# Scatters before the wait for the scatter-adds, a later weight load, and a row buffer for the last tile

**Profile.** The page is one execution under the profiler, slowest core; times in us unless marked ns, Lnnn a source line. Parts: engine busy times, 40 slices in busy tenths (PEclk is TensorE's granted clock), DMA queues, the critical chain, the costliest instruction groups (busy, mean ns, idle before and its releaser), DMA issues.

```text
span 1087.5 us, 25592 instructions
## 1 busy us (share of the span) xinstructions
PE 1038.7 (96%) x7495; PEld 901.4 (83%) x7495; DVE 849.7 (78%) x2758; ACT 558.1 (51%) x1271; POOL 568.0 (52%) x633
## 2 busy tenths in 40 slices
PE   4999999999999999888999999999999999999994
PEld 4577776566666666787999999999999999999994
DVE  7899994999999999965677686776776776776663
ACT  4788885455455454534454454454544544544442
POOL 5333333448888887656544445445445444444343
PEclk9999999999999999998999999999999999999998
DMA  5100000011111113333432333224323323322221
GB/s 155 45 1 0 0 0 1 10 33 40 57 53 38 57 54 95 93 81 69 93 51 50 79 46 88 45 41 93 51 50 73 51 49 74 51 30 31 31 29 15
DMA packets 76434, 54.43 MB, mean 50 GB/s; under 512 B 7924, under 2 KB 70600, under 8 KB 76360
## 3 DMA queue, kind: packets, MB, share of 16 engines
q0 software_dynamic: 26176, 26.89, 14.6%
q1 hardware_dynamic: 50184, 26.66, 9.0%
HBM read 26.90 MB, written 26.62 MB: 49 GB/s over the span
## 4 chain that ended last, share of the span: by engine, by line
PE 80%; DVE 7%; issue 3%; ACT 3%; DMA 3%; POOL 2%; SPq 1%; DVEq 0%; POOLq 0%; ACTq 0%
PE ps L1304 11%; PE ps L1306 11%; PE ps L1305 11%; PE ps L1216 9%; PE ps L1169 4%; PE ps L1120 4%; PE ps L1329 3%; PE ps L1296 3%; PE ps L1331 3%; PE ps L1330 3%; PE ps L1297 3%; PE ps L1298 3%; PE ps L1204 2%; PE ps L1133 2%; PE ps L1077 2%
## 5 line engine op out<-in xcount | busy, mean ns | idle before, releaser
L1304 PE MATMUL ps<-g1h,wh 128*128 128x256 f32 x1072 | 314.5, 293 | 2.7 <-ACT region L1018 2.0
L1306 PE MATMUL ps<-g1h,wl 128*128 128x256 f32 x1072 | 302.4, 282 | 0.0
L1305 PE MATMUL ps<-g1l,wh 128*128 128x256 f32 x1072 | 302.0, 282 | 0.0
L792 POOL DMA_INDIRECT out_dram<-region,ids_cur x134 | 213.1, 1590 | 149.4 <-DVE region L1727 114.2
L1304 PEld LDWEIGHTS ps<-g1h,wh 128*128 128x128 f32 x1072 | 202.4, 189 | 4.2 <-issue 2.5
L1305 PEld LDWEIGHTS ps<-g1l,wh 128*128 128x128 f32 x1072 | 202.9, 189 | 0.0
L1306 PEld LDWEIGHTS ps<-g1h,wl 128*128 128x128 f32 x1072 | 202.3, 189 | 0.0
L745 POOL DMA_INDIRECT dispatched<-xrow,idx x128 | 131.3, 1026 | 50.4 <-issue 32.1
L1023 ACT ACTIVATE region<-ps,ebias 128x256 f32<-128x256 f32 x67 | 31.9, 476 | 239.9 <-PE ps L1331 239.9
L1012 ACT ACTIVATE region<-ps,ebias 128x256 f32<-128x256 f32 x268 | 112.9, 475 | 68.6 <-PE ps L1298 68.4
L1216 PE MATMUL ps<-region,tri 128*128 128x512 f32 x256 | 122.0, 599 | 2.0 <-DVE region L1522 1.5
(11 more groups left out here) (213 smaller groups left out, 2376.7 us busy)
## 6 DMA issues: line engine op xcount, KB each, us to landing
region<-dispatched SPq DMA_DIRECT2D x67, 132.0 KB
wraw<-in_L_ffn_W_dram POOLq DMA_DIRECT2D x24, 256.0 KB
dispatched<-padrow SPq DMA_DIRECT2D x36, 132.0 KB
xres<-in_L_attn_x_dram SPq DMA_DIRECT2D x16, 256.0 KB, 2.9
out_dram<-xres SPq DMA_DIRECT2D x16, 256.0 KB, 2.4
wraw<-in_L_ffn_W_dram POOLq DMA_DIRECT2D x6, 512.0 KB, 4.2
out_dram<-region,ids_cur POOLq DMA_INDIRECT x134, 3.3
dispatched<-xrow,idx POOLq DMA_INDIRECT x128, 2.3
```

Source lines behind the costliest of these rows:

```text
L792: pool.indirect_dma_start(out=out, out_offset=bass.IndirectOffsetOnAxis(ap=ids_cur[:, s:s + 1], axis=0), in_=yout[:, s, :], in_offset=None ...
L1304: pe.matmul(bank, wh[p][:, at2:at2 + P], g1h[:, k, :], start=(k == 0), stop=False)
L1305: pe.matmul(bank, wh[p][:, at2:at2 + P], g1l[:, k, :], start=False, stop=False)
L1306: last = pe.matmul(bank, wl[p][:, at2:at2 + P], g1h[:, k, :], start=False, stop=(k == EC - 1))
```

**Starting point.**

| what | value |
|---|---|
| median of 3 (lowest, highest) | 1091.43 us (1087.53, 1091.9) |
| profiled execution: time, its span | 1089.14 us, 1087.5 us |
| PE busy, whole span | 1038.7 us (96%) |
| PE busy in 480 to 500 us / 500 to 520 / 520 to 540 / 560 to 600 | 19.20 of 20 / 14.75 of 20 / 18.74 of 20 / 40.00 of 40 |
| POOL busy | 568.0 us (52%) |
| scatter-add (L792): one on POOL, issue to landing | about 1.6 us, 3.3 us |
| dispatch scatter (L745): one on POOL, issue to landing | about 1.0 us, 2.3 us |
| POOL idle ahead of the copy to `ids_cur` (L783), for adds to land | 130.1 us, 66 times |

**Reference program.**

```
x = x + mixer(layernorm(x)); x = x + binary_ffn(layernorm(x)); x = x + causal_kv_attention(layernorm(x))
# last layer, on n = layernorm(x), x of 16 x 512 rows of 128 floats
def _expert_mlp(x, W1, b1, W2, b2, W3, b3):
    h = gelu(x @ W1 + b1); h = gelu(h @ W2 + b2)        # 128 -> 512 -> 512
    return h @ W3 + b3                                    # 512 -> 128
scores = n @ expert_tokens.T
_, topk_idx = lax.top_k(scores, 2)
for i in range(8):
    w = mean(topk_idx == i, axis=-1, keepdims=True)
    outputs = outputs + _expert_mlp(n, W1[i], ...) * w
x = x + outputs
```

**Modification.** In the first three tiles the four dispatch scatters go between the two scatter-adds and the copy to `ids_cur`, where they followed both id copies. The third expert's weights are loaded behind `add_rows(5)` in place of `add_rows(4)`. For the last tile, its row numbers go to a buffer of their own (`ids_last`), ahead of the adds of the tile before it, and its result rows to `yout_last`, so that VectorE writes them without a wait for `m_cur`.

```diff
+        ids_last = sb("ids_last", [P, S], I32)
+        yout_last, at = carve(at, S, D)
...
+            def keep_last_ids(g):
+                wait_apart(pool, consts, (m_mid, g + 1))
+                pool.tensor_copy(ids_last[:, :], ids_mid[:, :]).then_inc(m_cur, 1)
...
-            def add_rows(g, ahead):
+            def add_rows(g, ahead, between=None):
                 if ahead == 2:
                     copy_ids(g + 2)
+                if ahead == 1:
+                    keep_last_ids(g + 1)
+                ids_of, rows_of = (ids_last, yout_last) if ahead == 0 else (ids_cur, yout)
                 wait_apart(pool, consts, (m_y, g + 1), (m_cur, g + 1))
                 for s in range(S):
                     pool.indirect_dma_start(
-                        out=out, out_offset=bass.IndirectOffsetOnAxis(ap=ids_cur[:, s:s + 1], axis=0),
-                        in_=yout[:, s, :], in_offset=None, compute_op=ALU.add).then_inc(m_added, 16)
-                if ahead >= 1:
+                        out=out, out_offset=bass.IndirectOffsetOnAxis(ap=ids_of[:, s:s + 1], axis=0),
+                        in_=rows_of[:, s, :], in_offset=None, compute_op=ALU.add).then_inc(m_added, 16)
+                if between is not None:
+                    between()
+                if ahead == 2:
                     shift_to_cur(g + 1)
-                if ahead == 2:
                     shift_to_mid(g + 2)
...
-            add_rows(0, 2)
-            scatter(B - 2, 0, range(4, 8))
-            add_rows(1, 2)
-            scatter(B - 1, 2, range(0, 4))
-            add_rows(2, 2)
-            scatter(B - 1, 2, range(4, 8))
-            for t in range(3, FULL - 1):
+            add_rows(0, 2, lambda: scatter(B - 2, 0, range(4, 8)))
+            add_rows(1, 2, lambda: scatter(B - 1, 2, range(0, 4)))
+            add_rows(2, 2, lambda: scatter(B - 1, 2, range(4, 8)))
+            for t in range(3, FULL):
                 add_rows(t, 2)
             pool.wait_ge(w_split, 2 * PIECES)
...
-            with pool.Fori(FULL - 1, count(pool, TILES_OF, 0)) as t:
+            with pool.Fori(FULL, count(pool, TILES_OF, 0)) as t:
...
-            def copy_rows(g):
+            def copy_rows(g, to=yout):
                 dve.wait_ge(m_yback, g + 1)
-                dve.wait_ge(m_cur, g + 1)
-                dve.tensor_copy(yout, ...).then_inc(m_y, 1)
+                if to is yout:
+                    dve.wait_ge(m_cur, g + 1)
+                dve.tensor_copy(to, ...).then_inc(m_y, 1)
...
-            copy_rows(final)
+            copy_rows(final, yout_last)
```

More of the change, by code:

```diff
@@ L848, in _ @@
                 add_rows(first + t, 2)
-            add_rows(count(pool, BEFORE_LAST_OF, NE - 1), 1)
-            add_rows(count(pool, LAST_OF, NE - 1), 0)
+            before_last, final = count(pool, BEFORE_LAST_OF, NE - 1), count(pool, LAST_OF, NE - 1)
+            add_rows(before_last, 1)
+            add_rows(final, 0)
         @block.scalar
@@ L1722, in split2 @@
                 split_hidden(g, range(EC), m_g2, g2f, g2h, g2l, m_h2, m_s2)
-            def copy_rows(g):
+            def copy_rows(g, to=yout):
                 dve.wait_ge(m_yback, g + 1)
-                dve.wait_ge(m_cur, g + 1)
-                dve.tensor_copy(yout, l3_ps[:, :].rearrange("p (s d) -> p s d", d=D)).then_inc(m_y, 1)
+                if to is yout:
+                    dve.wait_ge(m_cur, g + 1)
+                dve.tensor_copy(to, l3_ps[:, :].rearrange("p (s d) -> p s d", d=D)).then_inc(m_y, 1)
             def tile(h, prev, p, nxt, splits, enters):
```

**Effect.** New time over old: 0.9922, so faster.

| kernel | median, us | lowest to highest | runs |
|---|---|---|---|
| before | 1092.01 | 1087.53 to 1093.87 | 10 |
| changed | 1083.12 | 1080.74 to 1086.64 | 10 |

The ratio is 0.9922, with a 95% interval from 0.9906 to 0.9937: 0.8% faster, 8.9 us by the medians, 8.5 us by the ratio. The two profiled executions have spans of 1087.5 and 1078.9 us, 8.6 us apart.

A forecast was written before the change was run, and what follows sets the result against it. TensorE was taken as the bound, never idle from 560 us on. Gains of 5.0 + 1.4 - 0.4 = 6.0 us at the opening, zero for weights and 1.5 at the end gave 7.5, taken as 7: 1084.5 us, range 1081.5 to 1089.5.

The forecast's parts named there:

- The pause before tile 6: Opening: with the scatters moved into GpSimd's waits, TensorE's 5.01 us wait for tile 6's load goes, worth 5.0 us.
- The clock behind the pause: Behind tile 6's pause: fifteen matmuls at 0.21 us instead of 0.12, about 1.4 us to regain.
- The price on VectorE: Ids of tiles 1 and 3 reach their buffer about 0.4 us later; in-order VectorE holds TensorE up by as much.
- The later weights: Third expert's weights one tile later: tile 9 is delayed about as much as tile 8 was, so zero gain.
- The end: After the last transposes, VectorE's copy no longer waits for `ids_cur` until 1075.77: 1.5 us gained.
- The sum: Whole kernel: 6.0 us net at the opening, zero for the weights, 1.5 us at the end: 7.5 us.
- The shading: Whole kernel: the summed gain of 7.5 us was taken as 7.
- the landing of tile 6: Opening: tile 6's load lands near 508 us, just as TensorE wants it at 508.8, with little room.
- The way to a slower kernel: First three tiles: scatters outlast waits by 2.6 us per tile, VectorE passes it on; 7.8 lost, about 1097.5 us; slower 0.03.

**Why the prediction was right.**

**The main cause.** The kernel became 8.9 us faster (1092.01 to 1083.12 us) mainly because a TensorE pause of 5.01 us in front of tile 6 of the leading expert went away, and with it about 1.6 us of work at half speed behind it. That tile's load waits until every dispatch scatter has landed, and the last four scatters were held on GpSimd behind waits for scatter-adds that they don't depend on. With the scatters moved alone the kernel took 1083.66 us, against 1089.79 us of the kernel before timed beside it, a ratio of 0.9935, or 7.1 us.

VectorE splits the input of each tile once, and the distances from one tile's split to the next measure the pipeline below. Tiles are counted from 0.

**The pause before tile 6: predicted 5.0 us, measured 5.01 us.** TensorE's wait of 5.01 us is gone. From tile 5's split to tile 6's it was 14.97 us before and 9.96 after, also 5.01 us less, since 0.16 us of slow transposes and 0.16 us of waiting for VectorE, both below, cancel. The last scatter was forecast near 502 us in place of 507.82; it came at 501.15. Of that, 0.74 us is a lead that the changed kernel's execution had before the change could act, so the scatter itself came where it was forecast. The forecast had the tile land near 508 us, 0.8 us before TensorE wants it, and this was too tight: SyncE issued the load at 504.51 us, 3.36 us behind the last scatter where it was 3.72 us before. If it takes the 2.19 us of the kernel before, it lands near 506.7 us, an estimate, 1.6 us ahead of the transposes at 508.33.

**The clock behind the pause: predicted 1.4 us, measured 1.6 us.** From tile 6's split to tile 7's it was 10.55 us before and 9.08 after, 1.47 us less. The forecast counted these matmuls alone; tile 6's own transposes, ahead of the split, ran slow too, 0.69 us in place of 0.38, and from their start to the split it was 1.14 us before and 0.98 after, 0.16 us less. Before, the granted clock stood at 0.50, 1.2 GHz of 2.4, in 514 to 516 us; in the changed kernel it was 1.00 through 500 to 520 us. This is a second price of the pause, and it appears in no row as a wait: it is read from a matmul distance of 0.21 instead of 0.12 us in the chain of work that ended last. The Trainium skill, in "TensorE: Matmul & The Clock Gate", section "What's actually happening", says that the clock has only these two levels. The trace agrees where a window holds no change of level (0.50 in 514 to 516 us, 1.00 in 520 to 540); a value between them, such as 0.83 over 500 to 520 us, fits a mean over both.

**The price on VectorE: predicted 0.4 us, measured about 0.3 us.** VectorE's row copy waits for the row numbers in `ids_cur`, and these now come behind four scatters. It costs 0.15 us from tile 2 to 5 (33.56 to 33.71 us) and 0.16 us more ahead of the next second layer (TensorE waits 0.39 us there where it waited 0.23). With only the last group of scatters moved the same link cost 2.82 us: the row numbers came at 505.89 us, the split that TensorE needs came behind them, and only 2.5 us were won by the ratio, where all three groups won 7.1. So this price is small because the first two groups moved as well; they let the third tile's adds start at 493.35 us, as soon as that tile's rows were there (493.9 forecast).

**The later weights: predicted zero, and no gain was found.** Before, tile 8 waited 1.26 us for its load behind the weights; after, tile 9 waited 1.49 us. From tile 7 to 9 it was 19.45 us before and 19.54 after. With the weights put back in the changed kernel it took 1082.74 us, and tile 8 waited 2.11 us. The same place gave 0.7 us with the scatters moved alone, so the wait varies from profile to profile by more than the move could be seen to change. In every profile the load behind the weights was issued 3.1 to 3.2 us ahead of TensorE's need and landed 3.88 to 5.33 us behind its issue, against 2.19 us for tile 6's load in the kernel before, and some 2.2 us for tile 8's in the changed kernel, ahead of the weights: the wait is what this time to land has over 3.1 us. Why it differs by 1.5 us from profile to profile stays open.

**The end: predicted 1.5 us, measured 1.48 us.** The last row copy no longer waits for the adds of the tile before. With the last tile's buffers alone the kernel took 1088.73 us against 1089.79 us, ratio 0.9989 (0.9977 to 1.0002): too small to be clear in the time, plain in the trace, where the last tile's adds start 1.65 us behind its last transposes in place of 3.14. The wait that went away had guarded only the buffers: both tiles are of one expert, whose lists name a real row once, so the two tiles' adds don't meet on one. That matters, since the Trainium skill, in "DMA: Bandwidth & Descriptors", section "Rules for kernel authors", says that an accumulating DMA beside another access to the same bytes can lose a write, and to wait for the earlier one. No run here shows such a loss.

**The sum.** 7.5 us was forecast, shaded to 7. In the traces it is 5.01 for the pause, 1.63 for the clock and 1.48 for the end, less 0.31 on VectorE and 0.09 for the weights: 7.7 us. The medians give 8.9 us and the ratio 8.5 us, and the spans of the two traces differ by 8.55 us, of which 0.74 us were there before the change could act: that the measured gain is over 8 us is in part the luck of the executions. The shading was not called for, and the landing of tile 6 had 1.6 us of room, not 0.8; the term that was off most is the clock, by 0.2 us. The way to a slower kernel that the forecast named, scatters that outlast the waits they fill and hold VectorE, was a real mechanism: moving only the last group showed it at work, in a kernel that was still 2.5 us faster than before.

**What to carry to other kernels.**

On an in-order queue, look at what stands behind each wait and doesn't need it; independent work moved into the wait is free up to the wait's length, and beyond it as far as the readers of what is now written later can spare the time. Here four scatters, about 4.9 us, went into each of three waits of 1.9 to 3.1 us, and all twelve cost 0.3 us, so trace who these readers are. Price a pause of TensorE as the pause and the slow matmuls behind it. Where one move helps and the same move done in part doesn't, compare the start of the whole group, not only its last member.

**What the runs showed of the hardware.**

The clock fell behind a pause much shorter than the one that the change removed. Behind the 5.01 us pause the matmuls stood 0.21 us apart for some 3 us, and so they did behind the 2.82 us pause of the kernel with only the last four scatters moved: a granted clock of 0.50 in 508 to 510 us, and 1.00 again by 512 us. It cost about 1.2 us: from tile 5's input split to tile 6's that kernel took 13.59 us, the changed one 9.96, which is 3.63 us more, and only 2.43 us of it are waiting (2.82 against 0.39). The fall need not come inside the pause: behind the one of 2.82 us, which ended at 507.40 us, the matmuls at 507.62, 507.73 and 507.86 still stood 0.11 to 0.13 us apart, and only then 0.21; in the one of 5.01 us, from 508.76 to 513.77, the granted clock was 1.00 in 509 to 510 us and 0.50 in 511 to 512. Behind the pauses of 0.7, 1.3, 1.5, 1.7, 2.1 and 2.2 us for a load behind the weights, one in each of the six profiles, the clock stayed at 1.00.
